# Sixteen batches of a four-layer graph network: counted semaphores in place of a loop with barriers, and the next batch's first projections moved into the last layer

**Profile.** How to read it: one execution, slowest core, us unless ns; L and a number is a source line. 1 busy time by engine, 2 the same in 40 slices (tenths; PEclk the granted TensorE clock), 3 DMA queues, 4 the chain that set the end, 5 groups by cost and what they waited for, 6 DMA issues and landing times. The chain is left out here.

```text
span 6166.7 us, 142188 instructions
## 1 busy us (share of the span) xinstructions
PE 5132.4 (83%) x58200; PEld 3860.9 (63%) x58200; DVE 4930.6 (80%) x9718; ACT 3642.0 (59%) x5821; POOL 982.7 (16%) x639
## 2 busy tenths in 40 slices
PE   7969799697996969879698796987969879698796
PEld 4747567475675756757567575665756757566575
DVE  7778787787877888778887788877788777887778
ACT  5647656465664656646566465664657546575565
POOL 0020210202002030020300203002020020200202
PEclk9989899898998989989899898998989999899998
DMA  2010110201102011020110201102011110111101
GB/s 82 29 60 12 63 36 29 65 7 63 36 29 68 3 63 36 29 69 2 63 36 29 69 2 63 36 32 66 2 63 36 39 60 14 51 36 56 43 29 42
DMA packets 127245, 253.71 MB, mean 41 GB/s; under 512 B 23232, under 2 KB 59712, under 8 KB 126528
## 3 DMA queue, kind: packets, MB, share of 16 engines
q1 hardware_dynamic: 124688, 242.83, 12.2%
q10 hardware_dynamic: 1840, 0.96, 0.1%
HBM read 159.29 MB, written 17.30 MB: 29 GB/s over the span
## 5 line engine op out<-in xcount | busy, mean ns | idle before, releaser
L954 DVE CUSTOM_DVE_ANT_0 zbuf<-pair,maskN 128x1024 f32<-128x1024 f32 x1024 | 1250.3, 1222 | 83.1 <-PE pair L684 64.3
L516 ACT ACTIVATE pbuf<-zbuf,nmax 128x1024 f32<-128x1024 f32 x1024 | 1168.7, 1141 | 127.8 <-DVE nmax L954 127.8
L695 PE MATMUL pair<-identF,pbuf 128*128 128x128 f32 x8192 | 1114.7, 279 | 65.5 <-DVE wide L963 65.5
L695 PEld LDWEIGHTS pair<-identF,pbuf 128*128 128x128 f32 x8192 | 878.5, 141 | 302.9 <-issue 185.5
L329 POOL TENSOR_TENSOR rstd<-vareps,nhalf 128x2 f32<-128x2 f32 x324 | 281.7, 870 | 4712.7 <-DVE vareps L305 4712.7
L525 ACT ACTIVATE wide<-pair 128x512 f32<-128x512 f32 x1024 | 610.9, 597 | 408.8 <-PE pair L695 377.7
L601 ACT ACTIVATE zbuf<-headpairs,theta 128x1024 bf16<-128x1024 f32 x768 | 823.9, 1147 | 19.2 <-DVE wide L1131 17.5
L963 DVE COPY wide<-pair 128x512 f32<-128x512 f32 x1024 | 706.8, 690 | 126.6 <-PE pair L695 108.0
L852 PE MATMUL pair<-adjN,wide 128*128 128x66 f16 x8192 | 567.4, 197 | 201.6 <-DVE wide L1131 172.4
L852 PEld LDWEIGHTS pair<-adjN,wide 128*128 128x128 f16 x8192 | 533.5, 100 | 234.4 <-issue 107.4
L712 PE MATMUL pair<-wide,V 128*32 128x128 f32 x16384 | 643.1, 278 | 0.7
(11 more groups left out here) (155 smaller groups left out, 8697.0 us busy)
## 6 DMA issues: line engine op xcount, KB each, us to landing
headpairs<-in_adj SPq DMA_DIRECT2D x136, 512.0 KB, 9.8
headpairs<-qkparts SPq DMA_DIRECT2D x1024, 64.0 KB, 2.0
headpairs<-s_rows SPq DMA_DIRECT2D x128, 512.0 KB, 7.5
qkparts<-in_x SPq DMA_DIRECT2D x17, 1024.0 KB, 5.7
out<-x SPq DMA_DIRECT2D x64, 256.0 KB, 2.1
w<-in_L_gnn_W SPq DMA_DIRECT2D x2, 256.0 KB, 8.8
s_rows<-qkparts SPq DMA_DIRECT2D x16, 32.0 KB
wq<-in_L_gnn_Wq SPq DMA_DIRECT2D x1, 256.0 KB, 4.8
```

What stands on the lines that cost most here:

```text
L516: nc.scalar.activation(pbuf[:, u % 3, :], zbuf[:, u % 3, :], ACT.Exp, bias=nmax[:, u:u + 1], scale=-1.0, accum_out=den[:, HG * g + r:HG * ...
L695: last = nc.tensor.transpose(bank[4 + half][:, q * P:(q + 1) * P], pbuf[:, u % 3, j * P:(j + 1) * P], identF[:, :])
L954: nc.vector.tensor_tensor_reduce(out=zbuf[:, u % 3, :], in0=pair[u % 2][:, :], in1=maskN[:, it, :], scale=-1.0, scalar=3e38, op0=ALU.add, ...
```

**Old kernel.**

| | before |
|---|---|
| time, median of 3 | 6165.1 us |
| profiled execution: time, span | 6168.47 us, 6166.7 us |
| granted TensorE clock, mean | 0.938 |
| PE (matmul) busy | 5132.4 us, 83% |
| DVE (VectorE) busy | 4930.6 us, 80% |
| ACT (ScalarE) busy | 3642.0 us, 59% |
| POOL (GpSimd) busy | 982.7 us, 16% |
| instructions | 142188 |

**Computes.**

```python
h = maximum(layernorm(x), 0); x = x + L0(h, adj)
h = maximum(layernorm(x), 0); x = x + L1(h, adj)
h = maximum(layernorm(x), 0); x = x + L2(h, adj)
h = maximum(layernorm(x), 0); x = x + L3(h, adj)
# L0: 8 heads of 32; softmax(where(adj == 0, -inf, (h@Wq+bq)(h@Wk+bk)^T / sqrt(32))) (h@Wv+bv), then @Wo + bo
# L1: relu(h@W_upd + (adj^T @ (h@W_msg)) / deg + bias)
# L2: graph attention, 8 heads, e = leaky(s1[i] + s2[j] + edge[adj]), masked softmax over j, layernorm, elu
# L3: graph attention, one head, e = leaky(f1[i] + f2[j]), masked softmax over i, elu(attention @ (h@W))
```

**Patch.** The Python program now writes out all 16 batches one after another. Semaphores are never cleared: each wait adds the batch number times that semaphore's count per batch (`at`). There is no block end and no barrier between batches. For the next batch, the norm's statistics and roots go ahead of layer 3's loop, the normalising and the adjacency casts are spread over it on ScalarE, and TensorE runs the transposes (steps 0 and 1) and chunks 0 to 3 (steps 2 to 5) between the loop's products. Chunks 4 to 7 and the second half of the values go between the first units of layer 0's attention. The fp16 high parts are written by ScalarE and the low parts by VectorE, both straight from PSUM, into the space of `adjT`; the query scale is folded into `wq`. `bo` is added in place to the next nodes after layer 3's loop, and the last half of the output sum is done beside the first attention unit of the next batch. The last batch prepares no successor.

```diff
-    CHUNKS_BEFORE = 2
+    EARLY = 4
+    LATE_HIGH = {3: 4, 5: 5, 7: 6, 8: 7}
+    LATE_LOW = {5: 4, 7: 5, 9: 6, 10: 7}
...
-        parts16 = qkparts[:, :].bitcast(f16)
-        QH, QL, KH, KL = (parts16[:, k * DT * N:(k + 1) * DT * N].rearrange("p (t n) -> p t n", t=DT)
-                          for k in range(4))
+        QH, QL, KH, KL = (adjT[:, k * DT:(k + 1) * DT, :] for k in range(4))
...
-        def clear_signals():
-            nc.gpsimd.sem_clear(range(numbers[0], numbers[0] + len(names)))
-            nc.all_engine_barrier()
...
+        def at(name, b, count):
+
+            return b * PER_BATCH[name] + count
...
+        def query_key_half(p, half):
+
+            c, isk, nh = p // 4, (p // 2) % 2, p % 2
+            columns = slice(half * 256, half * 256 + 256)
+            for k in range(DT):
+                last = nc.tensor.matmul(chunk_bank(p)[:, columns], (wk if isk else wq)[:, k, c * P:(c + 1) * P],
+                                        hT[:, k, nh * 512 + half * 256:nh * 512 + half * 256 + 256],
+                                        start=(k == 0 and half == 0), stop=(k == DT - 1), skip_group_check=True)
+            return last
 
         def query_key_chunk(p):
 
             c, isk, nh = p // 4, (p // 2) % 2, p % 2
             for k in range(DT):
-                last = nc.tensor.matmul(bank[4 + p % 4], (wk if isk else wq)[:, k, c * P:(c + 1) * P],
+                last = nc.tensor.matmul(chunk_bank(p), (wk if isk else wq)[:, k, c * P:(c + 1) * P],
                                         hT[:, k, nh * 512:(nh + 1) * 512], start=(k == 0), stop=(k == DT - 1))
             return last
 
-        def start_layer0(pe):
-
-            for k in range(NT // 2):
-                ln_pair(pe, 0, k, 4 + k)
-            for p in range(CHUNKS_BEFORE):
-                pe.wait_ge(S["hT_ready0"], 2 * (p + 1))
-                query_key_chunk(p)
-
+        def chunk_bank(p):
+
+            return bank[4 + p] if p < 4 else bank[6 + p % 2]
+
+        def early_chunk(pe, b, p):
+
+            pe.wait_ge(S["hT_ready0"], at("hT_ready0", b, 2 if p == 0 else NT // 2))
+            query_key_chunk(p).then_inc(S["qk_psum"], 1)
+
+        def high_part(act, b, p):
+
+            c, isk, nh = p // 4, (p // 2) % 2, p % 2
+            act.wait_ge(S["qk_psum"], at("qk_psum", b, p + 1))
+            if b > 0 and p == 0:
+                act.wait_ge(S["pu_ready"], at("pu_ready", b - 1, NT))
+            nc.scalar.activation((KH if isk else QH)[:, c, nh * 512:(nh + 1) * 512], chunk_bank(p), ACT.Identity,
+                                 bias=(bk_c if isk else bq_c)[:, c:c + 1]).then_inc(S["qk_high"], 1)
+
+        def low_part(dve, b, p):
+
+            c, isk, nh = p // 4, (p // 2) % 2, p % 2
+            hi, lo, bias = (KH, KL, bk_c) if isk else (QH, QL, bq_c)
+            n5 = slice(nh * 512, (nh + 1) * 512)
+            dve.wait_ge(S["qk_high"], at("qk_high", b, p + 1))
+            nc.vector.scalar_tensor_tensor(lo[:, c, n5], chunk_bank(p), bias[:, c:c + 1], hi[:, c, n5],
+                                           ALU.add, ALU.subtract).then_inc(S["k_parts" if isk else "q_parts"], 1)
+
+        def stacks_front(sp, b):
+
+            sp.wait_ge(S["adj_cast"], at("adj_cast", b, NT))
+            sp.wait_ge(S["q_parts"], at("q_parts", b, NH))
+            stack(sp, QP, (QH, QH, QL, QL), 0, S["query_pairs0"])
+            sp.wait_ge(S["k_parts"], at("k_parts", b, NH))
+            stack(sp, KP, (KH, KL, KH, KL), 0, S["key_pairs0"])
+            for h in range(1, HG):
+                stack(sp, QP, (QH, QH, QL, QL), h, S[f"query_pairs{h}"])
+                stack(sp, KP, (KH, KL, KH, KL), h, S[f"key_pairs{h}"])
+
+        def add_bias(pool, b):
+
+            pool.wait_ge(S["ln_x0"], at("ln_x0", b, NT))
+            if b > 0:
+                pool.wait_ge(S["pu_ready"], at("pu_ready", b - 1, NT))
+            nc.gpsimd.tensor_tensor(x_next[:, :, :], x_next[:, :, :],
+                                    bo_b[:, :].unsqueeze(1).to_broadcast([P, NT, D]), ALU.add).then_inc(S["biased"], 1)
...
-        with nc.Fori(0, B) as b:
-            with nc.Block() as block:
...
+                load_nodes(sp, 0)
+                load_adjacency(sp, 0)
+                stacks_front(sp, 0)
+                for b in range(B):
...
+                    if b + 1 < B:
+                        sp.wait_ge(S["big_lo_front"], at("big_lo_front", b, 2))
+                        sp.wait_ge(S["big_lo_back"], at("big_lo_back", b, 2))
+                        load_nodes(sp, b + 1)
+                        sp.wait_ge(S["m_ready"], at("m_ready", b, H * OPS))
+                        load_adjacency(sp, b + 1)
+                        stacks_front(sp, b + 1)
...
-                    pool.wait_ge(out_written, OUT_WRITTEN)
-                    nc.gpsimd.sem_clear(range(out_written.num, out_written.num + 1))
-
-                    nc.gpsimd.tensor_tensor(x[:, :, :], x_next[:, :, :],
-                                            bo_b[:, :].unsqueeze(1).to_broadcast([P, NT, D]), ALU.add)\
-                        .then_inc(S["x_taken"], 1)
...
+                    if b + 1 < B:
+                        pool.wait_ge(S["ln_x3"], at("ln_x3", b, NT))
+                        norm_roots(pool, b + 1, 0)
...
-                        if j >= 3 and j % 2 == 1:
-                            norm_root(pool, 0, j // 2 - 1)
-                    norm_root(pool, 0, NT // 2 - 1)
-
-                @block.scalar
-                def _(act):
-
-                    for p in range(2 * DT * NH):
-
-                        c, isk = p // 4, (p // 2) % 2
-                        if p >= CHUNKS_BEFORE:
-                            act.wait_ge(S["qk_psum"], p + 1 - CHUNKS_BEFORE)
-                        if p >= 4:
-                            act.wait_ge(S["k_parts" if isk else "q_parts"], 2 * (p % 2 + 1))
-                        nc.scalar.activation(whole[:, p % 4, :], bank[4 + p % 4], ACT.Identity,
-                                             bias=(bk_c if isk else bq_c)[:, c:c + 1],
-                                             scale=1.0 if isk else QSCALE).then_inc(S["qk_wide"], 1)
-
+                    if b + 1 < B:
+                        add_bias(pool, b + 1)
...
+                        if u in LATE_HIGH:
+                            high_part(act, b, LATE_HIGH[u])
...
+                    if b + 1 < B:
+                        for k in range(2):
+                            normalise(act, b + 1, 0, k, x_next)
...
+                        if b + 1 < B:
+                            if k < 2:
+                                normalise(act, b + 1, 0, 2 + k, x_next)
+                            else:
+                                cast_adjacency(act, b + 1, k - 2)
+                    if b + 1 < B:
+                        for k in range(NT // 2):
+                            hT_pair(act, b + 1, 0, k, 4 + k)
+                            cast_adjacency(act, b + 1, 2 + k)
+                        for t in range(6, NT):
+                            cast_adjacency(act, b + 1, t)
+                        for p in range(EARLY):
+                            high_part(act, b + 1, p)
...
+                    def values_half(k, half):
+
+                        if half == 0:
+                            part = "k_parts" if k >= 2 else "q_parts"
+                            pe.wait_ge(S[part], at(part, b, k % 2 + 1))
+                        last = project(bank[4 + k][:, half * D:(half + 1) * D], 0, 2 * k + half, wv)
+                        if half == 1:
+                            last.then_inc(S["v_psum"], 1)
+
+                    def late_half(p, half):
+
+                        if half == 0 and p < 6:
+                            pe.wait_ge(S["v_ready"], at("v_ready", b, p - 1))
+                        elif half == 0:
+                            pe.wait_ge(S["q_parts"], at("q_parts", b, NH + p - 5))
+                        last = query_key_half(p, half)
+                        if half == 1:
+                            last.then_inc(S["qk_psum"], 1)
...
+                        elif b > 0:
+                            pe.wait_ge(S["x_done3"], at("x_done3", b - 1, 2 * u + 2))
...
-                    for k in range(NT // 2):
-                        pe.wait_ge(S["qk_wide"], 2 * DT * NH - 3 + k)
-                        project_pair(0, k, wv, S["v_psum"])
-                        if k == 1:
-                            scores(0)
+                    for k in range(2):
+                        values_half(k, 0)
+                        values_half(k, 1)
+                    scores(0)
                     for u in range(UNITS + 13):
                         if u == 2:
-                            pe.wait_ge(S["v_ready"], NT // 2)
+                            pe.wait_ge(S["v_ready"], at("v_ready", b, 2))
+                        if u == 9:
+                            pe.wait_ge(S["v_ready"], at("v_ready", b, NT // 2))
                         if 2 <= u < UNITS + 2:
```

(170 more changed lines are left out.)

418 lines of the change are left out of this document (200 added, 218 removed).

**Effect.** Faster: a run takes 2.2% less time than it did.

The changed kernel takes 6030.2 us (median of 4 runs, 6029.2 to 6034.1), against 6166.7 us for the kernel before in the same comparison: a ratio of 0.978, 95% interval 0.9763 to 0.9797. That is 136.5 us faster. Forecast were 5943 us in a range of 5885 to 6010; the direction was right, and the gain was over-estimated by 86 us.

A forecast was written before the change was run, and what follows sets the result against it. TensorE, almost idle between batches, was to become the limit of the last layer's loop; about 13.5 us at 15 boundaries (202 us) plus 20 us from start and last batch gave 6165 - 222 = 5943 us, range 5885 to 6010.

The forecast's parts named there:

- the gap: Last layer's last product to next batch's first scores, 27.9 us before: only two value projections (3.62 us) remain, scores 21.8 us earlier.
- the loop's size: Last layer's loop on TensorE: 6.7 of 36.5 us free, four chunks 7.2 and transposes about 2 added, ending near 3099.3.
- The sum: Last layer's loop end on TensorE: 3060.3 + 29.8 for eight products + 9.2 for chunks and transposes = 3099.3.
- code loading would not change: Instruction fetch: the loop already fetched 8.09 MB on one queue, every pass anew, so writing out the batches changes nothing.
- about 7 us come back: First attention units of the next batch: four chunks lie there with TensorE nearly full, costing about 7 us per boundary.
- 1 to 2 us: Last layer's start: early norm statistics and GpSimd's subtraction behind the next norm's roots may delay it by 1 to 2 us.
- 20 us from the start and the last batch: Both ends of the kernel: an estimated 20 us more gained at the start and from the last batch, which prepares no successor.
- 13.5 forecast: Net gain at each of 15 batch boundaries, after the losses in the first units and last layer's start: about 13.5 us.

**Why the prediction was wrong in size.**

**The main cause of the 136 us.** Before the change, 27.94 us lay between the last layer's last product and the next batch's first scores; now it is 3.29 us. Rows account for it: 6.10 us of transposes and two chunks (3096.80 to 3102.90), 5.55 us in which TensorE stood, 12.84 us of six more chunks (3108.45 to 3121.29), of which 2.5 us are the lower clock, and 3.45 us of value projections, which stay. Four chunks and the transposes went into the last layer's loop, which grew by 2.06 us, and four chunks went among the attention units. Two kernels in between divide the gain. Writing out the loop alone, with the old order of work and its barrier, brought 38.7 us (6130.9 against 6169.6). The changed kernel with a barrier put back between the batches took 6056.7 us, 74 us less than that; what lies between these two is the moved work, and that the semaphores are no longer cleared. Without the barrier it is 6030.2 us, another 26.5 us less. The moved work is the largest part. (The three add to 139 us, as the kernel before took 3 us more beside these runs.)

**Right: the gap; the loop's size in part by luck.** The prediction had the first scores follow 3.7 us behind the last product, and TensorE become the limit of the last layer's loop, which would grow by 2.5 us. Measured were 3.29 us and 2.06 us, and behind the first product TensorE does run almost without a break (busy for 33.21 of 33.30 us). But two errors cancel in the 2.06. The sum took each product at the 3.72 us of a row that stands alone; between chunks it takes 3.45 us from start to start (3027.25 to 3030.70), some 2.2 us less for eight. Against that, the first product came behind 4.34 us of idle time and ran at a mean granted clock of 0.68: it took 5.38 us instead of 3.69 before, 1.7 us that the sum did not have. This loss stays in every run with the moved work; at 15 boundaries it is some 25 us, an estimate from these two rows. The prediction also said that code loading would not change; the queue moved 7.60 MB against 8.09.

**Wrong: "about 7 us come back" in the first units, because TensorE is nearly full there.** The step charged the four chunks there with 7 us, and put the wait ahead of them at nothing. Measured were 9.15 us from the first scores to the first product with the values, and they are made otherwise: 2.49 us behind the first transposes, where the chunks lie, and 6.66 us ahead of them. That 7 and 9.15 lie near each other is chance. Before the change TensorE was not nearly full: transposes and scores of a unit fill 1.30 us from start to start, of the 1.76 us that a unit took. The lengths of the records, 1.06 + 0.59 us, make it look full, but their ends overlap. With the four chunks computed on 32 of their 512 columns the kernel took 5999.6 us, only 1.9 us less per batch.

The 6.66 us are in the main a wait that the sum had not seen, and what hangs on it: the second unit's scores go into the PSUM banks that still hold the second half of the last layer's output, which VectorE adds up only after the first unit's mask. TensorE idled 4.14 us, the value projections stood behind those scores in its order, and after the idle stretch the granted clock was 0.50, so that half of them took 3.62 us where the other half took 1.89. With these projections set ahead of the second scores the kernel took 5975.9 us, 54 us less. That is 3.6 of the 6.66 us per boundary; the first transposes came 5.87 us sooner, but the units behind them then waited, first of all for the second exponential.

The Trainium skill, on the page "TensorE: Matmul & The Clock Gate", section "What's actually happening", says that the default state is throttled and that activity releases it; these traces agree, with 0.50 behind the idle 4.14 us and 1.00 where the values filled them.

**Wrong: "1 to 2 us" for the later start of the last layer.** It was 3.66 us. The prediction had the right neighbours, the early norm statistics and GpSimd's subtraction, but the wrong size, and it did not have what makes it: not a queue of work but a hold. A shift of 0.15 us on VectorE, released by GpSimd's last root, started 0.07 us behind GpSimd's next operation, the 4.51 us subtraction, and lasted 4.46 us. The maxima of the last layer stand behind it. With GpSimd waiting for that shift the kernel took 5978.8 us, 51 us less, the shift 0.16 us, and the way to the exponential was 27.43 us against 27.33 before the change, so that the statistics themselves cost next to nothing.

The Trainium skill, on the page "SBUF — State Buffer", section "SBUF: two separate sides", tells that a VectorE operation with two SBUF inputs and a GpSimd operation that reads SBUF lock the same port pair, and that the one which starts first keeps it for the whole instruction; the 4.46 us agree with that rule, and so does the exchange of the order.

**Wrong: 20 us from the start and the last batch.** This term had no rows. The first scores do come 5 us earlier in the first batch (57.9 against 62.9 us), but its first units give that back, and layer 1 opens at 217.3 against 217.0 us; the end is 3.4 us shorter. So 17 of the 86 us of error lie here. Another 66 are 4.4 us at each of 15 boundaries, 13.5 forecast less 9.1 measured: about 2 each from the first units and from the last layer's start, and a small rest elsewhere. The last 3 us are the difference between the profiled executions, which give these stretches, and the medians.

**Both waits together.** With the values set ahead of the second scores and GpSimd waiting for the shift, the kernel took 5931.0 us. That the forecast 5943 lies so near is partly chance, since it charged the chunks too much and credited the ends too much.

**What to carry to other kernels.**

When work moves across a stage's border, list for each buffer that the next stage writes first who still reads it, and put into that wait, in the engine's own order, work that does not need the buffer: here 54 us lay in the order of two statements. Where a tiny operation of VectorE is released by GpSimd, and GpSimd's next operation is a long one, try the order in which the tiny one goes first; here one added wait gave 51 us. And room on TensorE is read from start to start of its rows, not from the sum of their lengths.

**What the runs showed of the hardware that was not expected.**

A block end and its barrier held TensorE for 1.38 us (loop written out, semaphores cleared) and 1.63 us (barrier put back into the changed kernel), but with the restart of the hardware loop behind them it was held for 5.55 us, although the loop and the written-out program fetched about as much code (8.09 and 7.60 MB). Idle stretches of 2.72, 4.14, 4.34 and 5.55 us were each followed by matmuls at the lower clock (5.38 us against 3.69 for a product behind 2.72 and 4.34, 3.62 against 1.89 for 8 value matmuls, 6.13 against 3.67 for two chunks), while 1.38, 1.63 and 1.73 us were not. The 2.72 us are those ahead of the last layer's first product with GpSimd waiting for the shift, the 1.73 us those before the change.
